# Order of the first loads and of the weight tiles in a fused cross-attention and expert kernel

**Profile.** One profiled execution on the slowest core, in us unless ns is written; L12 is line 12 of the kernel. 1 busy time (PEld: TensorE's weight loads), 2 busy tenths in 40 slices (PEclk: granted clock), 3 DMA queues, 4 the chain that ended last, 5 costly groups with the idle time before them and its releaser, 6 DMA issues.

```text
span 435.7 us, 11701 instructions
## 1 busy us (share of the span) xinstructions
PE 401.5 (92%) x3122; PEld 364.2 (84%) x3122; DVE 382.0 (88%) x1275; ACT 286.0 (66%) x818; POOL 216.2 (50%) x330
## 2 busy tenths in 40 slices
PE   0668789999999999999999999999999999999995
PEld 0557788888889898888989898888989898898994
DVE  3966799999999999999999999999999999989663
ACT  2655577776677667676677667676677667775441
POOL 3402245445665654445665554445665555554533
PEclk9999699999999999999999999999999999999999
DMA  4830111111111111011111111011111111111000
GB/s 101 207 68 2 23 22 33 21 21 33 33 30 30 33 33 33 18 21 33 33 30 30 33 33 33 18 21 33 33 31 31 32 20 20 20 20 19 14 14 25
DMA packets 54852, 14.56 MB, mean 33 GB/s; under 512 B 44947, under 2 KB 54835, under 8 KB 54835
## 3 DMA queue, kind: packets, MB, share of 16 engines
q1 hardware_dynamic: 54690, 14.22, 14.9%
q10 hardware_dynamic: 144, 0.13, 0.1%
HBM read 10.14 MB, written 4.19 MB: 33 GB/s over the span
## 4 chain that ended last, share of the span: by engine, by line
DVE 46%; issue 24%; PE 15%; ACT 5%; SPq 4%; DVEq 3%; POOL 2%; DMA 1%; ACTq 0%; POOLq 0%
DVE pden L674 5%; DVE st L636 5%; DVE SM L669 4%; DVE AU L688 4%; DVE ON L764 3%; DVE selg L776 2%; DVE xn L773 2%; DVE XS L653 2%; ACT TH L568 2%; DVE X L804 2%; DVE mx L663 2%; PE U L403 2%; PE U L405 2%; PE U L404 2%; DVE ag L639 2%
## 5 line engine op out<-in xcount | busy, mean ns | idle before, releaser
L875 POOL TENSOR_TENSOR GW<-GT,WG 128x384 f32<-128x384 f32 x64 | 52.9, 826 | 128.3 <-DVE WG L797 123.4
L403 PE MATMUL U<-WU_hi,X_hi 128*128 128x384 f32 (+1 forms) x256 | 92.0, 359 | 0.0
L405 PE MATMUL U<-WU_hi,X_lo 128*128 128x384 f32 (+1 forms) x256 | 87.1, 340 | 0.0
L404 PE MATMUL U<-WU_lo,X_hi 128*128 128x384 f32 (+1 forms) x256 | 86.9, 339 | 0.0
L879 POOL TENSOR_TENSOR AW<-AU,GW 128x384 f32<-128x384 f32 x64 | 66.5, 1040 | 6.5 <-DVE ag L643 0.5
L838 POOL TENSOR_TENSOR rs<-ag,half 128x1 f32<-128x1 f32 x64 | 35.1, 549 | 65.8 <-DVE ag L643 65.8
L559 ACT ACTIVATE PR<-SM 128x512 f32<-128x512 f32 x64 | 40.2, 631 | 40.5 <-DVE SM L669 40.4
L421 PE MATMUL SB<-DN_hi,AT_hi 128*128 128x256 f32 x192 | 59.3, 309 | 3.7 <-DVE AT_lo L694 3.6
L553 ACT ACTIVATE KT<-T 32x256 fp32r<-32x256 f32 x128 | 48.0, 375 | 10.4 <-PE T L359 9.3
L423 PE MATMUL SB<-DN_hi,AT_lo 128*128 128x256 f32 x192 | 54.1, 282 | 0.0
L422 PE MATMUL SB<-DN_lo,AT_hi 128*128 128x256 f32 x192 | 53.7, 280 | 0.0
(11 more groups left out here) (87 smaller groups left out, 1009.9 us busy)
## 6 DMA issues: line engine op xcount, KB each, us to landing
out<-X SPq DMA_DIRECT2D x32, 128.0 KB, 1.7
X<-in_x SPq DMA_DIRECT2D x28, 128.0 KB, 2.0
VB<-in_ctx SPq DMA_DIRECT2D x128, 16.0 KB, 2.1
GU_raw<-in_L_ffn_gate_up_proj SPq DMA_DIRECT2D x8, 192.0 KB, 3.6
CTX<-in_ctx SPq DMA_DIRECT2D x28, 32.0 KB, 1.8
DN_raw<-in_L_ffn_down_proj SPq DMA_DIRECT2D x8, 96.0 KB, 3.7
X<-in_x SPq DMA_DIRECT2D x1, 512.0 KB, 5.5
WC_raw<-in_L_xattn_Wc SPq DMA_DIRECT2D x4, 64.0 KB, 4.0
```

Source lines behind the costliest of these rows:

```text
L403: pe.matmul(o, X2_hi[:, k, :], WU_hi[:, k, cols], start=(k == 0), stop=False)
L404: pe.matmul(o, X2_hi[:, k, :], WU_lo[:, k, cols], start=False, stop=False)
L405: m = pe.matmul(o, X2_lo[:, k, :], WU_hi[:, k, cols], start=False, stop=(k == KC - 1))
L875: pool.tensor_tensor(GW[:, cols].rearrange("p (g i) -> p g i", i=I), GT[:, cols].rearrange("p (g i) -> p g i", i=I), WG[:, n * h:(n + 1) * ...
```

**Old kernel.**

- median of three runs: 438.67 us (437.98 to 438.96)
- the profiled execution: 437.5 us, span 435.7 us
- PE busy in the span: 401.5 us (92%)
- VectorE busy: 382.0 us (88%)
- ScalarE busy: 286.0 us (66%)
- GpSimd busy: 216.2 us (50%)
- PE, VectorE and ScalarE busy, 120 to 400 us: 275.83, 262.75, 197.97 of 280 us
- PE busy, 0 to 10, 10 to 30, 30 to 50 us: 0.72, 14.58, 12.84 us

**Reference program.**

```python
x = x + xattn(layernorm(x), ctx, ctx)     # 16 query heads, 4 key/value groups of 16, softmax over 64 keys
                                          # then out @ Wc.T + bc
x = x + ffn(layernorm(x))
# ffn:
logits = x @ gate_weight.T                # 32 experts
top_val, top_idx = top_k(softmax(logits), 8); top_val /= sum(top_val)
w_tg = sum of top_val over the chosen experts whose merge_groups is g     # 8 groups
gu = gate_up_proj[dominant_experts]       # 8 x 192 x 256
dn = down_proj[dominant_experts]          # 8 x 256 x 96
gate, up = split(x @ gu.T)
out = sum over g of w_tg[g] * ((silu(gate) * up) @ dn[g].T)
```

**Patch.** SyncE now issues the indices, the context and two pairs of X, and then each expert's gate and up load right behind the reading of its index. ScalarE's queue issues the first two pairs of X, the projection and router weights, the bias and the merge groups. Units 0 to 2 stand in the middle of step 0 and the eight gate and up units at its end, through three banks (U0, U1 and the bank PV of the values); the six down units stand in step 1. The masks of the groups move from VectorE to GpSimd.

```diff
--- before.py
+++ after.py
@@ -139,6 +139,7 @@
         PV = bank("PV")
 
 
+        x_first = sem("x_first")
         x_early = sem("x_early")
         ctx_early = sem("ctx_early")
         x_in = sem("x_in")
@@ -157,6 +158,7 @@
         vb_zero = sem("vb_zero")
         consts_ready = sem("consts_ready")
         mgf_ready = sem("mgf_ready")
+        masks_ready = sem("masks_ready")
         prep_t = sem("prep_t")
         prep_hi = sem("prep_hi")
         prep_lo = sem("prep_lo")
@@ -243,10 +245,12 @@
         for c in range(FC):
             units.append(("dn", c, DN_hi[:, c, :], DN_lo[:, c, :], D))
         NU = len(units)
+        NGU = 3 + PIECES * KC
+        PREP_BANKS = [U[0], U[1], PV]
 
 
         def unit_bank(n):
-            cols = U[n % 2][:, 0:units[n][4]]
+            cols = (PREP_BANKS[n % 3] if n < NGU else U[(n - NGU) % 2])[:, 0:units[n][4]]
             return cols.rearrange("p (k e) -> p k e", k=KC) if units[n][0] == "router" else cols
 
         def alone(eng):
@@ -263,12 +267,10 @@
         LAST = PAIRS + 4
 
 
-        PREP = [[range(0), range(0), range(0, 2)]]
-        for i in range(1, 3):
-            a = 8 * i - 6
-            PREP.append([range(a, a + 3), range(a + 3, a + 6), range(a + 6, a + 8)])
         NONE = [range(0)] * 3
-        PREP = [[[n for n in place if n < NU] for place in places] for places in PREP]
+        PREP = [[range(0), range(0, 3), range(3, NGU)],
+                [range(NGU, NGU + 2), range(NGU + 2, NGU + 4), range(NGU + 4, NU)]]
+        assert NGU % 3 == 2 and FC == 6
 
         def schedule(eng, step):
 
@@ -306,18 +308,13 @@
                                      ctx_keys[:, bass.ds(2 * p + b, 1), :]
                                      .rearrange("k b (g d) -> k (b g) d", g=NG)).then_inc(v_in, 16)
 
-            load(X, x_rows, 0, EARLY, x_early)
+            sp.dma_start(DOM[:, :], dominant.rearrange("(a g) -> a g", a=1)).then_inc(dom_in, 16)
             load(CTX, ctx_rows, 0, EARLY, ctx_early)
-            sp.dma_start(DOM[:, :], dominant.rearrange("(a g) -> a g", a=1)).then_inc(dom_in, 16)
-            for c in range(KC):
-                for h2 in range(2):
-                    sp.dma_start(WC_raw[:, c, h2, :, :], wc[c * P:(c + 1) * P, :]
-                                  .rearrange("o (g a d) -> o g a d", g=NG, a=2)[:, :, h2, :]).then_inc(wc_in, 16)
-            sp.dma_start(GW_raw[:, :], gate_w).then_inc(router_in, 16)
-            sp.dma_start(MGI[:, :], merge_groups.rearrange("(a e) -> a e", a=1).to_broadcast([P, E])).then_inc(router_in, 16)
+            load(X, x_rows, 2, EARLY, x_early)
             sp.wait_ge(dom_in, 16)
-            experts = [sp.value_load(DOM[0:1, g:g + 1], min_val=0, max_val=E - 1) for g in range(G)]
+            experts = []
             for g in range(G):
+                experts.append(sp.value_load(DOM[0:1, g:g + 1], min_val=0, max_val=E - 1))
                 sp.dma_start(GU_raw[:, g, :, :], gate_up[bass.ds(experts[g], 1), :, :]
                              .rearrange("a (h i) k -> (a i) h k", h=2)).then_inc(gu_in, 16)
             for g in range(G):
@@ -383,6 +380,8 @@
                 pe.wait_ge(pt_ready, 2 * p + b + 1)
                 if b == 0:
                     pe.wait_ge(v_in, 64 * p + 64)
+                    if first(p, 0):
+                        pe.wait_ge(prep_lo, NGU)
                     if not isinstance(p, int) or p > 0:
                         pe.wait_ge(x1_ready, p)
                 for g in range(NG):
@@ -428,9 +427,9 @@
 
                 for n in place:
                     kind, which = units[n][:2]
-                    if n >= 2:
-                        pe.wait_ge(prep_lo, n - 1)
-                    tb = U[n % 2]
+                    if n >= 3:
+                        pe.wait_ge(prep_lo, n - 2 if n < NGU else n - 1)
+                    tb = PREP_BANKS[n % 3] if n < NGU else U[(n - NGU) % 2]
                     if kind == "wc":
                         if which == 0:
                             pe.wait_ge(wc_in, 16 * 2 * KC)
@@ -532,7 +531,14 @@
 
         @block.scalar
         def _(act):
+            act.dma_start(X[:, 0:2, :], x_rows[:, 0:2, :]).then_inc(x_first, 16)
+            for c in range(KC):
+                for h2 in range(2):
+                    act.dma_start(WC_raw[:, c, h2, :, :], wc[c * P:(c + 1) * P, :]
+                                  .rearrange("o (g a d) -> o g a d", g=NG, a=2)[:, :, h2, :]).then_inc(wc_in, 16)
+            act.dma_start(GW_raw[:, :], gate_w).then_inc(router_in, 16)
             act.dma_start(BC[:, :], bc.rearrange("(a d) -> a d", a=1).to_broadcast([P, D])).then_inc(bias_in, 16)
+            act.dma_start(MGI[:, :], merge_groups.rearrange("(a e) -> a e", a=1).to_broadcast([P, E])).then_inc(router_in, 16)
 
             def xs_part_hi(p):
                 act.wait_ge(xn1_ready, p + 1)
@@ -695,13 +701,6 @@
                                   AT_hi[:, n * w:(n + 1) * w, :].rearrange("p c t -> p (c t)").bitcast(F32),
                                   ALU.subtract).then_inc(a_lo, 1)
 
-            def group_masks():
-                dve.wait_ge(router_in, 32)
-                dve.tensor_copy(MGF[:, :], MGI[:, :]).then_inc(mgf_ready, 1)
-                dve.wait_ge(mgf_ready, 1)
-                for g in range(G):
-                    mk = dve.tensor_scalar(MASK[:, g, :], MGF[:, :], float(g), None, ALU.is_equal)
-
             def prepare(place):
                 for n in place:
                     dve.wait_ge(prep_hi, n + 1)
@@ -737,6 +736,8 @@
                     dve.max(top8[:, :], LG[:, :]).then_inc(top_ready, 1)
                 if streamed(ln):
                     dve.wait_ge(x_in, 16 * (ln - EARLY + 1))
+                if first(ln, 2):
+                    dve.wait_ge(x_early, 16)
                 if ln is not None:
                     norm_stats(ln, st1, st1_ready)
                 if ln is not None:
@@ -772,6 +773,8 @@
                     dve.wait_ge(rs2_ready, m + 1)
                     dve.tensor_scalar(xn2[:, :], pair(X, m), ag2[:, 0:1], rs2[:, 0:1], ALU.subtract, ALU.mult).then_inc(xn2_ready, 1)
                 if u is not None:
+                    if first(u, 0):
+                        dve.wait_ge(masks_ready, 1)
                     dve.wait_ge(sel_ready, u + 1)
                     dve.tensor_tensor(selg[:, :, :], MASK[:, :, :], sel[:, :].unsqueeze(1).to_broadcast([P, G, E]),
                                       ALU.mult).then_inc(selg_ready, 1)
@@ -818,15 +821,13 @@
 
             dve.wait_ge(ident_ready, 1)
             dve.tensor_copy(ident_r[:, :], ident[:, :]).then_inc(identr_ready, 1)
-            dve.wait_ge(x_early, 16)
+            dve.wait_ge(x_first, 16)
             for p in range(2):
                 norm_stats(p, st1, st1_ready)
                 dve.wait_ge(st1_ready, p + 1)
                 norm_aggr(st1, ag1, ag1_ready)
                 norm_var(p, ag1, ag1_ready, var1_ready)
                 norm1(p)
-                if p == 1:
-                    group_masks()
                 xs_part_lo(p)
             schedule(dve, step)
 
@@ -878,6 +879,14 @@
                 pool.wait_ge(gw_ready, 2 * q + n + 1)
                 pool.tensor_tensor(AW[:, cols], AU[:, cols], GW[:, cols], ALU.mult).then_inc(aw_ready, 1)
 
+            def group_masks():
+                pool.wait_ge(router_in, 32)
+                pool.tensor_copy(MGF[:, :], MGI[:, :]).then_inc(mgf_ready, 1)
+                pool.wait_ge(mgf_ready, 1)
+                for g in range(G):
+                    mk = pool.tensor_scalar(MASK[:, g, :], MGF[:, :], float(g), None, ALU.is_equal)
+                mk.then_inc(masks_ready, 1)
+
             def step(ld, ln, nxt, s, v, m, u, d, prep):
                 if streamed(nxt):
                     pool.wait_ge(ctx_in_, 16 * (nxt - EARLY + 1))
@@ -891,6 +900,8 @@
                     rsqrt(m, ag2, var2_ready, rs2, rs2_ready)
                 if nxt is not None:
                     k_lo(nxt)
+                    if first(nxt, 2):
+                        group_masks()
                     add_bias(nxt)
                 if ln is not None:
                     rsqrt(ln, ag1, var1_ready, rs1, rs1_ready)
```

**Effect.** Change in run time: -1.3%.

The kernel after takes 432.96 us (432.15 to 433.05), the kernel before 438.64 us (437.98 to 438.96). The ratio is 0.9868 with a 95% interval of 0.9851 to 0.9885: 5.7 us or 1.3% faster. The forecast of 438.1 us, with a range down to 436.2, was wrong.

The account below looks back on a forecast made before the run. In the first three steps no engine is saturated; the chain of waits runs through SyncE's issues. Step 0 +7.6, step 1 -4.2, step 2 -3.5, start -0.3 sum to -0.4 us: 438.1 us, range 436.2 to 440.3.

Parts of the forecast that it names:

- step 0: First step, now with all eight gate and up tiles at its end: scores of step 1 near 26.8, 7.6 us later.
- step 1: Second step, 17.1 us before: loses the wait for the values, six short tiles for eight, about 12.9 us, 4.2 less.
- step 2: Third step, 14.0 us before: loses all its seven tiles, estimated at 0.5 us each on its chain, 3.5 less.
- the start: Before the first scores: smaller first load of X gains 0.3 us at most, as ScalarE issues eight transfers and loads its table.
- the wait for the values: In step 1: values' transfer ended at 25.18; with earlier expert loads, there by about 21.5, so the wait goes.
- The faster clock that the forecast hoped for: In the first three steps: a denser TensorE run might bring the faster clock earlier, gaining a little more; no size given.
- Steps 3 and later: The steps from 3 on, after the first three: claimed to be the same.
- The masks' departure from VectorE: The masks leave VectorE at a place where it then waits for the scores anyway: gain nothing.

**Why the prediction was wrong.**

The forecast was 438.1 us, with nearly nothing gained. The kernel took 432.96 us for 438.64. The forecast had the outline (a longer step 0, paid back in steps 1 and 2, and an earlier start), but it mis-sized all four terms to the same side. It put step 0 at 7.6 us more (measured 6.2), step 1 at 4.2 less (6.0), step 2 at 3.5 less (4.3) and the start at 0.3 less (1.4). The largest miss is step 1, and there the reason was wrong too: the forecast held the transfer of the values for a wait worth removing.

**The main cause of the gain.** The eight gate and up tiles are now formed in one run instead of in small groups between the products of steps 1 and 2. Three of the eight are transposed while ScalarE still works on K, and the other five take 0.72 us each, with TensorE alone on the chain. Forming them costs step 0 6.2 us more and gives back 6.0 us in step 1 and 4.3 us in step 2; with 1.4 us of earlier start, that is the 5.5 us of the trace. The run needs two things. With two banks in place of three the kernel took 435.96 us, so the third bank is worth 3.0 us. With the down weights loaded ahead of the gate and up weights it took 435.21 us, and TensorE stood idle 5.65 us until its weights came, where it stands 1.77 us in the kernel after. The new places of the tiles with the old loads took 436.54 us, and the new loads with the old places took 436.31 us. Neither half brings more than 2.3 us; together they bring 5.7. Compared with the kernel that has the new loads only, the new places with two banks win just 0.35 us, which is within the spread of the runs. It is the third bank that makes the run pay.

**Step 0: the step that failed first.** I said that the scores of step 1 would come 7.6 us later, at 26.8. They came 4.8 us later, at 23.95; 1.4 us of the miss is the start, which was a term of its own, and 1.4 us is this term. I let ScalarE reach the tiles near 20.3, which is 8.0 us after the old first scores at 12.31. It was there at 18.71, 7.8 us after the new ones, so that part was right. From there to the scores of step 1 I left 6.5 us, and it took 5.24. I had priced the five tiles that remain at 0.8 to 0.9 us each, and they took 3.62 us on TensorE together, without a wait. The single tile that I read in the old trace took 0.90 us. In the same trace eight transposes in a row, two tiles, took 1.54 us, so 0.77 a tile, and that was the row to price a run by:

```profile
26.32 1.54 PE L450 MATMUL U<-ident,GU_raw 96*128 96x96 f32 x8
```

**Step 1.** I said that it would lose 4.2 us; it lost 6.0. The forecast took off the wait for the values and a little for shorter tiles. The transfer of the values stood in the chain up to 25.18 us, but TensorE sat idle for it only 0.4 us, because it was busy with tiles nearly up to the same moment:

```profile
25.32 1.08 PE L389 MATMUL PV<-PT,VB 128*32 128x128 f32 x16 [0.39 <-DMA VB<-in_ctx]
```

With the new loads and the old places of the tiles, where this wait is gone, step 1 lost only 1.1 us (15.99 for 17.11), and step 2 took 1.2 us more. With the new places and the old loads it lost 5.4 us (11.73 for 17.11). So it was the tiles' place. In the kernel before, three tiles stood ahead of the second half of the probabilities and the value products, and five more between those and the next scores, each with its turn on ScalarE and VectorE. From the scores of step 1 to the value products it took 6.1 us before and 2.2 us after:

```profile
26.17 0.97 PE L388 MATMUL PV<-PT,VB 128*32 128x128 f32 x16
```

A part of these 3.9 us is the clock, as the eight score products took 1.20 us where they had taken 2.05. The step as a whole owes little to it. In the kernel with two banks the score products took 2.06 us, the value products came 3.6 us after their start, and step 1 was still 10.97 us long, where it is 11.07 in the kernel after:

```profile
27.72 2.06 PE L366 MATMUL SB<-KT,QT 128*128 128x256 f32 x8
```

With the new loads and the old places, two tiles in a row took 1.01 us in step 1 where they had taken 1.54, so a part of that step ran at the faster clock as well. It took 15.99 us all the same. The faster clock and the wait for the values together brought 1.1 us there. The faster clock that the forecast hoped for came in step 1 only: the score products of steps 2 and 3 took 2.06 us, before and after.

**Step 2.** I said 3.5 us less, and it was 4.3. If all of it is put down to the seven tiles, each cost 0.61 us on the chain for my 0.5. The term was only mis-sized.

**The start.** I said that at most 0.3 us would be gained, and it was 1.4. The reason I gave, that ScalarE issues its transfers and loads its table before it can round the first tile, is real, but its length was wrong. I had taken the four projection loads at what they cost on SyncE (3.8 us). On ScalarE's own queue they take 2.65 us:

```profile
1.23 2.65 ACTq L537 DMA_DIRECT2D WC_raw<-in_L_xattn_Wc  x4
...
3.72 0.43 DVE L642 BATCH_NORM_STATS2 st<-X 128x6 f32<-128x256 f32 x1 [0.95 <-DMA X<-in_x]
...
5.54 1.28 ACT L545 ACT_TABLE_LOAD   x1 [5.54 <-issue]
6.83 0.42 ACT L545 ACTIVATE XS<-xn 128x256 fp32r<-128x256 f32 x1
```

X is there 2.5 us earlier (3.72 for 6.23), and 1.1 us of that is lost again because ScalarE isn't free until 6.83. With all four pairs of X in one load, issued first by SyncE, the kernel was as fast (432.49 us), so the gain isn't from the smaller load. How far a late start carries is shown too: with the first load of X issued last of ScalarE's eight, the first scores came 6.4 us later and the kernel took 6.0 us longer.

The Trainium skill, "DMA: Bandwidth & Descriptors", section "Issuing engines are not separate DMA queues", says that starting transfers from several engines saves only the time on the sequencers, since all run on the same 16 DMA engines. The trace agrees as far as the issues go: six of them left SyncE, and its first expert load was issued at 3.14 us instead of 12.01. It shows one thing besides: the 512 KB of X landed after 5.5 us in the kernel before, with the projection weights behind them on SyncE's queue (6.0 us with the new tiles), and after 3.7 us with those weights on ScalarE's. These are single looks, and why X came earlier stays open.

The Trainium skill, "ScalarE: Activation LUTs", section "What ACT_TABLE_LOAD costs", gives about 1.28 us for the load of a table, and the trace has 1.28. Before the change it ran at 1.20 us, while X was still on its way; now it runs at 5.54, behind the issues, and is on the path.

**What held.** Steps 3 and later are nearly unchanged: the gap at the scores of step 4 is that of the two spans. The masks' departure from VectorE was forecast to bring nothing. It was not isolated, but VectorE began the maxima of the first scores 1.23 us after these scores both with the masks and without.

**What to carry to other kernels.**

Price a run of tiles by a run in the old trace, not by a single tile, and count those that can be finished while the next engine is still busy. Work that is formed once and passes from TensorE to ScalarE to VectorE was cheapest here in one run with enough banks that only one engine is on the chain, at a moment when a bank of a later stage is still free. It was dearer in small groups between the links of the main chain. Such a run needs its data early, so move the loads and the work together: either alone won 2.3 us at most, both 5.7. And a long row of issues in the chain of waits isn't the size of the wait: look at how long the engine sat idle at its end (here 0.4 us, behind a chain of 25 us).

**What the runs showed of the hardware that was not expected.**

The granted clock and the durations don't agree in the first 45 us of the kernel before. These rows give, for a stretch, the busy time of PE, PEld, DVE, ACT and POOL, then the granted clock, the DMA share and GB/s. The first fence is the kernel before, the second the kernel after:

```profile
34.00:36.20 2.20, 2.20 (x14) 2.20 (x13) 1.24 (x3) 0.87 (x2) 0.00 (x0) 1.00 0.03 7
36.20:38.40 2.20, 2.20 (x13) 2.20 (x12) 1.75 (x6) 0.71 (x2) 0.00 (x0) 1.00 0.00 0
...
47.00:50.00 3.00, 2.44 (x12) 2.32 (x12) 1.99 (x6) 1.92 (x6) 1.10 (x2) 0.50 0.01 2
```

```profile
19.00:21.40 2.40, 1.55 (x10) 1.55 (x11) 1.72 (x5) 1.46 (x4) 2.23 (x8) 0.50 0.33 77
21.40:23.20 1.80, 1.80 (x12) 1.58 (x12) 1.58 (x3) 1.32 (x3) 1.47 (x7) 0.50 0.36 79
23.90:25.20 1.30, 1.30 (x12) 1.30 (x12) 1.09 (x3) 0.70 (x2) 0.00 (x0) 0.99 0.00 0
```

In the kernel after, the eight score products took 1.20 us where 0.99 was granted, which is the level of 2.4 GHz, and 2.06 us from 35.02, where the clock was at 0.50, so 1.2 GHz. In the kernel before, the column says 1.00 at 36.2 to 38.4 us, and the same eight products took 2.06 us: by their duration they ran at the lower level. In this trace the duration of a known instruction is the safer reading.

The second thing is how late a load can come that is issued behind others. Issued eighth on ScalarE's queue, beside SyncE's expert loads, the 256 KB of X took 6.2 us to land; issued first, they took 3.0. This is one look at each.
